# Orders around unit 0 and around unit 7 of an attention and FFN kernel, one residual on VectorE, the results and their stores regrouped

## The diff under test

Around unit 0, ScalarE keeps q and k of the second half before it normalises batch 3, and VectorE adds the bias of batch 2 before the shift of batch 3 and fills unit 1 before the bias of batch 3. Around unit 7, VectorE takes `largest(7)` and `shift(7)` ahead of `second_norm(1)` and adds the residual of batch 2 itself (GpSimd did), with a semaphore of its own; TensorE turns the quantised batch 1 between values(6) and values(7), and does two hidden products ahead of the turn of batch 3's output; ScalarE copies that batch 1 ahead of batch 3's output. At the end, result 0 is computed between the last two roundings, and result 1 behind the last; batch 0 is stored alone, batches 1 and 2 in one transfer, both by the sync engine, and batch 3 and the last 5 rows by ScalarE.

```diff
@@ -160,7 +160,7 @@
         s_pe, s_max, s_sub, t_pe, p_done = sem("s_pe"), sem("s_max"), sem("s_sub"), sem("t_pe"), sem("p_done")
         oT_pe, oT_kept, o_pe, o_rinv, o_att = sem("oT_pe"), sem("oT_kept"), sem("o_pe"), sem("o_rinv"), sem("o_att")
 
-        h1_done, h_stat, h_mean, h_var, h_rstd = sem("h1_done"), sem("h_stat"), sem("h_mean"), sem("h_var"), sem("h_rstd")
+        h1_done, h1_dve, h_stat, h_mean, h_var, h_rstd = sem("h1_done"), sem("h1_dve"), sem("h_stat"), sem("h_mean"), sem("h_var"), sem("h_rstd")
         x2_done, x2_max, a_clip, a_scale = sem("x2_done"), sem("x2_max"), sem("a_clip"), sem("a_scale")
         xs_done, xd_done = sem("xs_done"), sem("xd_done")
         xdT_pe, xdT_done = sem("xdT_pe"), sem("xdT_done")
@@ -211,10 +211,10 @@
             sp.dma_start(wv[:], wvT.rearrange("(c p) n -> p c n", p=P)).then_inc(c_wv, 16)
             sp.dma_start(w1[:], w1T.rearrange("(c p) n -> p c n", p=P)).then_inc(c_w1, 16)
             sp.dma_start(w2[:], w2T.rearrange("(c p) n -> p c n", p=P)).then_inc(c_w2, 16)
-            sp.wait_ge(res_done, 2)
-            save(sp, 0, 2, slice(0, MAIN))
-            sp.wait_ge(res_done, 4)
-            save(sp, 3, 4, slice(0, MAIN))
+            sp.wait_ge(res_done, 1)
+            save(sp, 0, 1, slice(0, MAIN))
+            sp.wait_ge(res_done, 3)
+            save(sp, 1, 3, slice(0, MAIN))
             sp.wait_ge(out_saved, 16 * SAVES)
 
         @block.tensor
@@ -455,13 +455,16 @@
             turn_scores(7)
             turn_o(2)
             values(6)
-            keep_clock(2, 3)
+            keep_clock(1, 3)
+            turn_xd(1)
             values(7)
-            keep_clock(3, 3)
+            pe.wait_ge(xdT_done, 1)
+            keep_clock(2, 2)
+            hidden(0, 0)
+            hidden(0, 1)
             turn_o(3)
-            turn_xd(1)
             keep_clock(1, 0)
-            for m in range(4):
+            for m in range(2, 4):
                 hidden(0, m)
                 keep_clock(1, 0)
             keep_clock(3, 0)
@@ -592,9 +595,9 @@
             keep_qk(0, 0)
             keep_qk(0, 1)
             first_norm(2)
-            first_norm(3)
             keep_qk(0, 2)
             keep_qk(0, 3)
+            first_norm(3)
             keep_xT(2)
             keep_xT(3)
             for n in range(4):
@@ -620,8 +623,8 @@
             exponentials(6)
             keep_o(2)
             exponentials(7)
+            keep_xd(1)
             keep_o(3)
-            keep_xd(1)
             act.activation(unused[:], ones[0:1, 0:1], ACT.Silu)
             for m in range(4):
                 middle_tap(0, m)
@@ -655,16 +658,15 @@
             keep_scale()
             silu(1, 2)
             silu(1, 3)
-            act.wait_ge(res_done, 3)
-            save(act, 2, 3, slice(0, MAIN))
             act.wait_ge(res_done, 4)
+            save(act, 3, 4, slice(0, MAIN))
             save(act, 0, 4, slice(MAIN, T))
 
         @block.vector
         def _(dve):
-            def stats(src, st, mv, ve, count, counted, kept, var_ready, j):
-
-                dve.wait_ge(kept, j + 1)
+            def stats(src, st, mv, ve, count, counted, kept, n, var_ready, j):
+
+                dve.wait_ge(kept, n)
                 dve.bn_stats(st[:, j], src).then_inc(count, 1)
                 dve.wait_ge(count, j + 1)
                 dve.bn_aggr(mv[:, j], st[:, j]).then_inc(counted, 1)
@@ -678,7 +680,7 @@
 
             def first_stats(j):
 
-                stats(bank[j][0:T, 0:C], y_st, y_mv, y_ve, y_stat, y_mean, y_pe, y_var, j)
+                stats(bank[j][0:T, 0:C], y_st, y_mv, y_ve, y_stat, y_mean, y_pe, j + 1, y_var, j)
 
             def first_shift(j):
 
@@ -722,7 +724,13 @@
 
             def second_stats(j):
 
-                stats(h1[:, j], h_st, h_mv, h_ve, h_stat, h_mean, h1_done, h_var, j)
+                kept, n = (h1_dve, 1) if j == 2 else (h1_done, min(j + 1, 3))
+                stats(h1[:, j], h_st, h_mv, h_ve, h_stat, h_mean, kept, n, h_var, j)
+
+            def residual(j):
+
+                dve.wait_ge(o_att, j + 1)
+                dve.tensor_tensor(h1[:, j], att[:, j], yb[:, j], ALU.add).then_inc(h1_dve, 1)
 
             def second_norm(j):
 
@@ -858,10 +866,10 @@
             dve.wait_ge(c_late, 16)
             dve.tensor_copy(causal[:], big[0:T, CAUSAL:CAUSAL + T]).then_inc(c_causal, 1)
             fill(0)
+            add_bias(2, 2)
             first_shift(3)
-            add_bias(2, 2)
+            fill(1)
             add_bias(3, 3)
-            fill(1)
             add_bias(0, 3)
             add_bias(1, 3)
             largest(0)
@@ -892,11 +900,12 @@
             attended(1)
             quantise(0)
             second_stats(1)
-            second_norm(1)
             largest(7)
             shift(7)
+            second_norm(1)
             quantise(1)
             attended(2)
+            residual(2)
             second_stats(2)
             attended(3)
             second_norm(2)
@@ -930,10 +939,13 @@
             round_hidden(1, 1)
             scale_hidden(3)
             round_hidden(1, 2)
+            dve.wait_ge(a2w_done, 1)
+            result(0)
             round_hidden(1, 3)
+            result(1)
             dve.wait_ge(a2w_done, 2)
-            for j in range(B):
-                result(j)
+            result(2)
+            result(3)
 
         @block.gpsimd
         def _(pool):
@@ -985,7 +997,8 @@
             for unit in range(BY_DVE, UNITS):
                 fill(unit)
             for j in range(B):
-                residual(j)
+                if j != 2:
+                    residual(j)
                 root(h_rs, h_ve, h_var, h_rstd, j)
             for i in range(FK // 2):
                 add_tap(0, i)
```

## The program it belongs to

```python
h = tok(x)                                # two levels: 256 -> 131 -> 69 tokens
h = h + attn(layernorm(h))                # 16 heads of 16, causal, softmax
h = h + ffn(layernorm(h))
# ffn: bit_linear(x, w1) -> depthwise conv of 3 taps over the tokens -> silu -> bit_linear(h, w2)
# bit_linear: einsum(act_quant(x), weight_quant(w))
def act_quant(x):
    scale = 127.0 / jnp.clip(jnp.max(jnp.abs(x), axis=-1, keepdims=True), 1e-05)
    return jnp.clip(jnp.round(x * scale), -128, 127) / scale
```

## The kernel as it stood

| | value |
|---|---|
| time, median of 3 runs | 74.77 us (74.66 to 75.0) |
| time of the profiled execution | 74.77 us |
| its span on the slowest core (core 6) | 72.7 us (others 72.0 to 72.4) |
| busy share of the span: PE, DVE, ACT, POOL | 88%, 74%, 47%, 33% |
| chain that ended last, by engine | PE 49%, DVE 33%, issue 5%, ACT 4%, POOL 3% |
| DVE busy, 44.5 to 48 us | 3.08 of 3.50 us |
| DVE busy, 48 to 52, 52 to 56, 56 to 60, 60 to 64 us | 3.78, 3.90, 3.83, 3.90 of 4.00 us |
| DVE busy, 64 to 68.4 us | 4.26 of 4.40 us |
| three fillers (`keep_clock`) in the chain at 43.57 us | 0.76 us |
| from one filler to the next with a hidden product between them, at 45.83, 46.52 and 47.20 us | 0.69, 0.68 us |
| granted TensorE clock, core 6 | 0.992 |

### Profiler output for the unedited kernel

The page is one execution under the profiler, slowest core; times in us unless marked ns, Lnnn a source line. Parts: engine busy times, 40 slices in busy tenths (PEclk is TensorE's granted clock), DMA queues, the critical chain, the costliest instruction groups (busy, mean ns, idle before and its releaser), DMA issues.

```text
span 72.7 us, 1493 instructions; the slowest of 8 cores (72.0 to 72.7 us)
## 1 busy us (share of the span) xinstructions
PE 64.0 (88%) x547; PEld 48.5 (67%) x547; DVE 53.7 (74%) x152; ACT 34.4 (47%) x78; POOL 24.2 (33%) x38
## 2 busy tenths in 40 slices
PE   5999979799999999999999899999779978588910
PEld 2493639499978889889778555977679745156700
DVE  3000766696993889986996937999999999999950
ACT  0801443632675309959331534987869963200000
POOL 7800333992598000330032024422242043920000
PEclk9999999999999999999999999999999999999996
DMA  0497999995000000000000000000000000000014
GB/s 0 136 242 158 325 256 339 364 359 190 2 0 0 0 0 0 9 0 5 0 0 9 0 0 0 5 0 0 0 9 0 0 0 0 0 0 0 0 38 118
DMA packets 3155, 4.66 MB, mean 64 GB/s; under 512 B 247, under 2 KB 2125, under 8 KB 3149
## 3 DMA queue, kind: packets, MB, share of 16 engines
q1 hardware_dynamic: 3040, 4.49, 21.2%
q10 hardware_dynamic: 109, 0.09, 0.5%
HBM read 4.29 MB, written 0.28 MB: 63 GB/s over the span
## 4 chain that ended last, share of the span: by engine, by line
PE 49%; DVE 33%; issue 5%; ACT 4%; POOL 3%; DVEq 1%; POOLq 0%; ACTq 0%
PE pair L283 12%; PE pair L225 7%; PE pair L298 5%; DVE sl L784 4%; PE pair L232 4%; PE pair L255 3%; PE pair L311 3%; DVE amx L810 3%; PE pair L281 3%; PE pair L397 3%; PE pair L263 2%; DVE hq L839 2%; DVE sl L810 2%; DVE u L832 2%; PE pair L323 2%
## 5 line engine op out<-in xcount | busy, mean ns | idle before, releaser
L225 PE MATMUL pair<-const-bfloat16-1.0 128*128 128x512 bf16 x49 | 16.6, 421 | 0.8 <-PEq L1036 0.8
L283 PE MATMUL pair<-k,qblk 128*128 128x69 f32 x80 | 12.5, 288 | 0.0
L283 PEld LDWEIGHTS pair<-k,qblk 128*128 128x128 f32 x80 | 11.6, 192 | 0.1
L353 PE MATMUL pair<-xdT,w 128*128 128x138 f32 x64 | 10.7, 289 | 1.0 <-ACT xdT L535 0.8
L353 PEld LDWEIGHTS pair<-xdT,w 128*128 128x128 f32 x64 | 9.4, 190 | 2.6 <-ACT xdT L535 1.4
L281 PE MATMUL pair<-causal,rows 69*128 69x69 bf16 x40 | 7.9, 198 | 0.7 <-DVE yb L691 0.7
L522 ACT ACTIVATE pT<-pair 69x552 f32<-69x552 f32 x8 | 5.0, 627 | 7.0 <-PE pair L298 7.0
L974 POOL TENSOR_TENSOR h<-att,yb 69x256 f32<-69x256 f32 x4 | 3.0, 747 | 15.2 <-DVE att L720 15.2
L966 POOL TENSOR_TENSOR qblk<-q,small 128x552 f32<-128x552 f32 x6 | 7.2, 1215 | 2.3 <-ACT q L509 2.2
L225 PEld LDWEIGHTS pair<-const-bfloat16-1.0 128*128 128x128 bf16 x49 | 4.9, 105 | 3.9 <-issue 2.1
L548 ACT ACTIVATE sl<-pair,small,taps_w 128x138 f32<-128x138 f32 x16 | 6.8, 457 | 0.3 <-PE pair L353 0.2
(11 more groups left out here) (91 smaller groups left out, 118.9 us busy)
## 6 DMA issues: line engine op xcount, KB each, us to landing
xin<-in_x SPq DMA_DIRECT2D x4, 256.0 KB, 5.3
w<-in_w1T SPq DMA_DIRECT2D x1, 1024.0 KB, 9.8
w<-in_w2T SPq DMA_DIRECT2D x1, 1024.0 KB, 11.8
wqk<-in_wqkT SPq DMA_DIRECT2D x2, 256.0 KB, 6.4
wv<-in_wvT SPq DMA_DIRECT2D x1, 256.0 KB, 7.9
big<-in_late SPq DMA_DIRECT2D x1, 162.5 KB, 7.2
out<-res SPq DMA_DIRECT2D x1, 128.0 KB
fb<-in_bands SPq DMA_DIRECT2D x1, 99.0 KB
```

Of the source, the lines that this page charges most:

```text
L225: pe.matmul(bank[at], nc.const_aps.tensor(1.0, (P, P), BF16), nc.const_aps.tensor(1.0, (P, 512), BF16), start=True, stop=True, skip_group_ ...
L283: mm = pe.matmul(bk[:, c * T:(c + 1) * T], qblk[:, m, j, c * P:(c + 1) * P], k[:, m, tok(j)], start=False, stop=c == QC - 1, skip_group_ch ...
L353: mm = pe.matmul(bank[FFN_BANKS[n % len(FFN_BANKS)]][:, 0:width(g)], w1[:, c, m * P:(m + 1) * P], xdT[:, c, toks(g)], start=c == 0, stop=c ...
```

## Timing with the edit

Change in run time: +6.2%.

The changed kernel takes 79.44 us (79.28 to 79.54, 4 runs) against 74.72 us (74.66 to 75.0, 4 runs) before: a ratio of 1.062 (95% interval 1.059 to 1.066). The forecast was 75.0 us, and its range ended at 75.4. Ratios in this document compare executions within 1.5% of the fastest of their kernel, because single executions can take some per cent longer.

What follows compares the result with a forecast made beforehand. Three stretches with different limits: TensorE almost unbroken up to 34 us, TensorE at unit 7, then VectorE busy some 95% to the results. 74.77 - 0.15 (small gaps) + 0.4 (end) = 75.0 us, range 74.45 to 75.4.

Steps and rivals of the forecast that it cites:

- all but 0.02 of 0.85: Unit 7: of 0.85 us gained, almost all lost waiting for att(3); turn of batch 3's output near 44.15 against 44.17.
- a stretch of 0.45 us: Unit 7: values(7), at 43.12 us before, was to come near 42.25 and end near 42.65.
- The two hidden products: Ahead of the turn of batch 3's output: about 1.0 us, by the table's 0.69 with a filler.
- the two issues of ScalarE behind the last result: End: batch 3 and the last rows issued after results near 70.0 us, two of 0.54; end near 71.1, 0.4 lost.
- the other outcomes that were named: Turn of batch 3's output 0.3 us later than counted: 75.45 us; turn early with VectorE following: 74.2 us.

## Looking back

### Why the prediction was wrong

**The main cause.** The kernel became slower by 6.2% (79.44 against 74.72 us) because VectorE's fill of the query matrix of unit 1 (batch 0, second half of its heads) now meets GpSimd's two fills. It took 2.57 us instead of 0.72 on 7 of the 8 cores, the bias of batch 3 had been put behind it, and so TensorE stood still for 0.96 us ahead of the scores of unit 1; behind that wait its granted clock fell to 1.2 GHz on four cores of the profiled execution, on the slowest for 6.8 us of full work. With one wait added that lets GpSimd's fills begin only after VectorE's, and all else of the change kept, the fill took 0.72 us again and the kernel 1.007 times the time before (0.997 to 1.016). With only the two orders around unit 0 changed (ScalarE keeps the second half's q and k before it normalises batch 3; VectorE takes the fill ahead of that bias) it took 1.051 times (1.045 to 1.058).

**The step that failed.** The forecast said that the first scores would start 0.45 us earlier and that this would arrive at unit 7. The first half was right: the bias addition ended at 13.95 us (forecast 13.97), and the scores started at 14.20 (forecast 14.22). The second half failed: it took the scores of unit 1 to follow on without a wait, and they waited 0.96 us. For that the fill of unit 1 had to cost its old 0.72 us at its new place, ahead of the bias. The forecast never asked what GpSimd does at that time. The trace of before had the sign, here on core 1:

```profile
13.28 1.10 POOL L966 TENSOR_TENSOR qblk<-q,small 128x552 f32<-128x552 f32 x1
...
14.48 1.73 POOL L966 TENSOR_TENSOR qblk<-q,small 128x552 f32<-128x552 f32 x1
...
14.52 0.72 DVE L697 TENSOR_TENSOR qblk<-q,small 128x552 f32<-128x552 f32 x1
```

GpSimd's second fill took 1.73 us instead of 1.10, next to VectorE's fill. One of the two engines was already waiting for the other, and it was GpSimd; no engine waits for its fills at that point. The change swapped the loser.

**Why it swapped.** ScalarE keeps the q of the second half before it normalises batch 3, so GpSimd's second fill, which needs that q, is ready when its first ends, and the two follow each other without a gap (13.80 to 15.97), and VectorE's fill begins 0.2 us behind the first. With ScalarE's order alone put back, VectorE's fill and GpSimd's second one started within 0.05 us of each other, VectorE's took 0.73 us and GpSimd's 1.66, and the kernel was at 1.014 times the time before (1.002 to 1.027). With VectorE's bias put back ahead of the fill instead, the fill still took 1.52 us on four of eight cores, TensorE waited 0.67 us there, and the kernel ran between 76.11 and 81.94 us (before beside it between 75.05 and 78.97). The Trainium skill, page "SBUF — State Buffer", section "SBUF: two separate sides", says that a VectorE instruction with two inputs in SBUF shares a pair of ports with a GpSimd instruction that reads SBUF, and that whichever starts first holds the pair for the whole instruction. Both fills multiply two SBUF operands, and the trace agrees: 0.72 us alone, and 2.57 with 1.98 us of it until GpSimd's end. The measurement adds that the fill waited through a second GpSimd instruction as well, which began 0.88 us after the fill. And in the trace of before GpSimd's second fill is recorded 0.04 us ahead of VectorE's and still is the one that waited, so starts that lie this close do not tell which engine was first.

**What the clock made of it.** On the slowest core the first turn of scores came 3.92 us later than before: 0.65 us of this was there when the scores of unit 1 started, and 3.27 came behind it, nearly all at half the clock (the 16 products of the second projection took 3.78 us instead of 1.93). The wait itself costs about 1.1 us: from the first scores of unit 0 to those of unit 1 it takes 2.80 us on the slowest core, and 1.67 us on the one core without it. Cores with the wait and the full clock had spans of 73.7 to 73.8 us, those with a fallen clock 75.1 to 77.4. Over all its executions 17 of 32 cores had a mean clock below 0.98; of the kernel before, in later sessions, 10 of 104. With 5 filler products, whose result nobody reads, in the wait it was 2 of 32, although in the profiled execution the fill took its 2.57 us and the scores were as late on five cores. The time is that of the unluckiest of 8 cores: one with a fallen clock set it in all four executions of the changed kernel, in 9 of 14 of the kernel before in the later sessions, and, by their times of 74.66 to 75.0 us, in none of the four that give the 74.72. Part of the 6.2% is that luck: against the medians of before in the later sessions, 76.62 and 76.13 us, the 79.44 us are some 4% more. The Trainium skill, page "TensorE: Matmul & The Clock Gate", section "What's actually happening", says that the clock is set by how busy TensorE has been of late; the granted clock here agrees: it fell behind the wait on four of seven cores, and held on all eight of the profiled execution where fillers stood in the wait.

**The other steps.** Around unit 7 the forecast was that VectorE would lose what had been gained while it waits for batch 3's attention, since two of the FFN's first products (`hidden`) stand ahead of the turn that it needs. The trace shows that wait with 1.10 us. On the one core without the long fill the last product ahead of this stretch, that of unit 7's values, started 1.19 us earlier than on the same core before (41.19 against 42.38), and VectorE's next work only 0.47 us earlier (43.59 against 44.06): 0.7 us were lost there. The forecast had lost all but 0.02 of 0.85, so it was right in kind and, with 0.15 us of both gains coming from earlier inputs on that core, too pessimistic by about 0.3. (Its working has a slip of 0.05: a stretch of 0.45 us that starts at 42.25 ends at 42.70, not 42.65. The two hidden products, put at 1.0 us, took 0.93.) At the end the forecast gave 0.4 us for the two issues of ScalarE behind the last result; from the last result to the end of the span it is 3.0 us against 2.7, so 0.3. On the core without the long fill the two cancel: its results ended 0.25 us earlier than before (69.00 against 69.25, with 0.15 of that from its earlier inputs), and its span stayed at 72.0 us. With the orders around unit 0 put back, cores with the full clock took 73.2 us in the median against 72.5 before, so the rest of the change costs some 0.7 us by itself; with only the meeting of the fills removed, and the early scores kept, they took 72.8. The forecast of 75.0 us is near what the kernel does without that meeting, 1.007 times 74.72, which is 75.2. The meeting of the fills was not seen at all, and neither the range nor the other outcomes that were named held it.

**What stays open.** What decides whether VectorE gets in between two GpSimd instructions. On one core of the changed kernel it did (1.08 us), where GpSimd's first fill had itself been delayed (1.33 us) and the fill was issued 0.84 us behind its start; on the other seven it was issued some 0.2 us behind. It also did on one core with fillers in the wait (0.91 us, issued 0.92 us behind) and on one with unit 0 alone changed (0.91 us, issued 1.27 us behind), and there too GpSimd's first fill had been delayed (1.24 and 1.59 us). No run varied that alone. Nor is it shown what decides on which core the clock falls: of the seven cores with the wait it fell on four.

### What to carry to other kernels

Before an instruction of VectorE is moved, look in the timeline at what GpSimd does at the new time: an operation like this fill, with two operands in SBUF, took the length of GpSimd's work on top (2.57 us instead of 0.72), and what stood behind it in the list waited as well. An instruction of GpSimd that takes longer than its siblings, here 1.73 us against 1.10, can be the sign that such a meeting is already there and only has a harmless loser. And put a price on an idle gap of TensorE by the clock behind it too: here a wait of 0.96 us cost up to 3.3 us more in the work that followed.

### What the runs showed of the hardware

- A VectorE multiplication of 128 x 552 floats took 0.72 us alone, 1.52 us when issued 0.2 us into one GpSimd multiplication of the same size, and 2.57 us when issued 0.2 us into the first of two in a row; GpSimd's took 1.10 us alone and 1.66 to 1.73 us when it was the one that waited.
- In the profiled execution of the changed kernel the granted clock fell to 1.2 GHz on four of the seven cores on which TensorE had waited 0.93 to 0.96 us, for 3.4 us on three of them and 6.8 us on one. With the two orders around unit 0 changed alone it fell on three of six such cores. It held on the four cores with a wait of 0.67 us (bias put back ahead of the fill). That a wait under 1 us is followed by 3.4 to 6.8 us at half the clock was not expected.
- The length of the wait alone does not decide: behind waits of 2.5 to 2.6 us for late inputs, ahead of the first scores, the clock fell on one core (unit 0 alone changed) and held on two (with fillers ahead of the scores of unit 1).
